# Self and cross attention scores: split fp32 products against plain fp32 products of two heads at once

**Profiler page.** The page is one execution under the profiler, slowest core; times in us unless marked ns, Lnnn a source line. Parts: engine busy times, 40 slices in busy tenths (PEclk is TensorE's granted clock), DMA queues, the critical chain, the costliest instruction groups (busy, mean ns, idle before and its releaser), DMA issues.

```text
span 1056.3 us, 16567 instructions
## 1 busy us (share of the span) xinstructions
PE 968.7 (92%) x5840; PEld 722.4 (68%) x5840; DVE 523.5 (50%) x1861; ACT 503.1 (48%) x1310; POOL 37.3 (4%) x56
## 2 busy tenths in 40 slices
PE   4998999998989999899979989999889899898998
PEld 3765886566658776667856658766666687676676
DVE  2198246576554214594122963466755431148920
ACT  2597213664651024793335962157467210449921
POOL 3000100000000001000000010000000000010000
PEclk9999999697999999999989999998979999999999
DMA  7210313000000020000322003310000000200022
GB/s 238 99 54 2 113 35 133 1 2 1 1 1 1 1 80 1 1 1 2 120 65 81 2 1 120 113 48 2 2 1 2 2 1 0 80 1 1 2 75 75
DMA packets 25398, 41.14 MB, mean 39 GB/s; under 512 B 2496, under 2 KB 18960, under 8 KB 25312
## 3 DMA queue, kind: packets, MB, share of 16 engines
q1 hardware_dynamic: 22656, 33.25, 9.3%
q0 software_dynamic: 912, 3.51, 1.0%
q10 hardware_dynamic: 1744, 3.28, 0.9%
HBM read 38.98 MB, written 1.05 MB: 38 GB/s over the span
## 4 chain that ended last, share of the span: by engine, by line
PE 63%; DVE 23%; issue 7%; ACT 5%; ACTq 1%; POOL 1%; DMA 0%; SPq 0%; DVEq 0%; POOLq 0%
PE bank L726 33%; PE bank L742 10%; DVE masked L1161 8%; PE bank L664 6%; DVE probs L1189 5%; PE bank L715 3%; PE bank L635 3%; PE bank L751 3%; ACT probs L994 2%; PE bank L701 2%; DVE qT L1199 1%; DVE h L1206 1%; PE bank L709 1%; PE bank L627 1%; DVE rsum L1180 1%
## 5 line engine op out<-in xcount | busy, mean ns | idle before, releaser
L994 ACT ACTIVATE probs<-masked,negmax 128x256 f32<-128x256 f32 (+1 forms) x384 | 176.4, 483 | 28.6 <-DVE negmax L1161 28.5
L664 PE MATMUL bank<-ident,probs 128*128 128x128 f32 x976 | 166.7, 299 | 20.4 <-DVE probs L1189 14.5
L664 PEld LDWEIGHTS bank<-ident,probs 128*128 128x128 f32 x976 | 109.1, 147 | 74.4 <-issue 54.7
L902 ACT ACTIVATE probsT<-bank 128x512 f32<-128x512 f32 (+1 forms) x228 | 127.8, 566 | 49.2 <-PE bank L664 48.8
L1161 DVE CUSTOM_DVE_ANT_0 masked<-bank,media 128x256 f32<-128x256 f32 x256 | 97.2, 419 | 64.2 <-PE bank L605 64.2
L726 PE MATMUL bank<-hT,w_gu 128*128 128x256 f32 (+1 forms) x384 | 84.7, 381 | 3.5 <-DVE hT L1143 3.5
L1189 DVE TENSOR_SCALAR probs<-probs,rsum 128x256 f32<-128x256 f32 x256 | 80.9, 358 | 4.6
L726 PEld LDWEIGHTS bank<-hT,w_gu 128*128 128x128 f32 (+1 forms) x384 | 68.0, 179 | 19.1 <-DVE hT L1143 4.0
L605 PE MATMUL bank<-kT,qT 64*128 64x256 f32 x512 | 71.5, 399 | 5.2 <-DVE negmax L1161 4.2
L701 PE MATMUL bank<-probsT,v 128*64 128x256 f32 x512 | 65.4, 400 | 3.4 <-ACT probsT L902 3.4
L1167 DVE TENSOR_REDUCE negmax<-bank 128x2 f32<-128x512 f32 x68 | 45.8, 688 | 45.6 <-PE bank L635 38.1
(11 more groups left out here) (149 smaller groups left out, 1371.2 us busy)
## 6 DMA issues: line engine op xcount, KB each, us to landing
w<-L_W SPq DMA_DIRECT2D x8, 1024.0 KB, 6.5
w_kv<-L_Wkv SPq DMA_DIRECT2D x8, 512.0 KB, 4.7
w_q<-L_Wq SPq DMA_DIRECT2D x4, 1024.0 KB, 7.5
w_o<-L_Wo SPq DMA_DIRECT2D x4, 1024.0 KB, 9.9
w_gu<-L_v_gate SPq DMA_DIRECT2D x2, 688.0 KB, 4.3
w_gu<-L_l_gate SPq DMA_DIRECT2D x2, 688.0 KB, 5.7
w_gu<-L_v_up SPq DMA_DIRECT2D x2, 688.0 KB, 6.9
w_gu<-L_l_up SPq DMA_DIRECT2D x2, 688.0 KB, 8.1
```

The costliest lines, as they stand in the source:

```text
L664: last = tr(PT[:, at:at + P], probs[:, n % PROBS, t, k * P:(k + 1) * P], ident[:, :])
L902: return nc.scalar.activation(dst, src, ACT.Copy, scale=scale)
L994: last = nc.scalar.activation(probs[:, n % PROBS, t, 0:cols], scores, ACT.Exp, bias=negmax[:, n % SMALL, t:t + 1], scale=sign, **summed)
```

**Old kernel.**

| what | value |
|---|---|
| time, median of 3 | 1055.39 us (1053.78 to 1061.71) |
| span of the profiled execution | 1056.3 us |
| TensorE matmuls, busy | 968.7 us (92%), 5840 instructions |
| TensorE weight loads, busy | 722.4 us (68%) |
| VectorE, busy | 523.5 us (50%) |
| ScalarE, busy | 503.1 us (48%) |
| self-attention score matmuls (L627) | 128 instructions, 64 rows |
| cross-attention score matmuls (L635) | 128 instructions, 32 rows |
| paired score matmuls of phases 0 and 4 (L605) | 512 instructions, 64 rows |
| granted TensorE clock, 184 to 242 us and 252 to 312 us | 0.85 and 0.89 of full |

**Computes.**

```python
H = 256; NH = 16; HD = H // NH; CC = 128; CHD = CC // NH
x = rms_norm(hidden_states, ln_in_w)
mixed = jnp.where(vm, x @ v_qkv, x @ l_qkv)
q, k, v = jnp.split(mixed, 3, axis=-1)
q, k, v = (heads(q, NH, HD), heads(k, NH, HD), heads(v, NH, HD))
q, k = apply_rotary(q, k, position_ids, l)
ctx = sdpa(q, k, v, causal=True)
...
ci = rms_norm(hidden_states, ln_post_cross_w)
cq = heads(ci @ cq_w, NH, CHD)
ckv = encoder_outputs @ ckv_w
ck, cv = jnp.split(ckv, 2, axis=-1)
cctx = sdpa(cq, ck, cv, causal=False)
# sdpa: scores = einsum('bhqd,bhkd->bhqk', q * scale, k); softmax; einsum with v
```

**Change tried.** q and k are no longer split. VectorE writes each head's 16 (self) or 8 (cross) columns into a field of 32, so that after the transposes each head lies in its own 32-row quarter; a transposed tile holds four heads. Scores of two heads are issued together, as plain fp32 matmuls of 16 or 8 rows in two different quarters, by the function that phases 0 and 4 already use. In self attention each tile needs two sets of four transposes in place of four.

```diff
             def paired_scores(phase, s, hd):
                 for a in range(2):
                     wait_scores_bank(head_no(phase, s, hd + a))
...
                 for t in range(TT):
                     for a in range(2):
-                        key, r = ("scores", phase, s, hd + a), slice(XD * a, XD * a + XD)
-                        last = mm(bank_of(key)[:, wide(t)], qT[s][r, hd // 2, tok(t)], kT[s][r, hd // 2, :],
-                                  start=True, stop=True, tile_position=(XD * a, 0))
+                        key, n = ("scores", phase, s, hd + a), T
+                        if kind == "x":
+                            q, k, j, r, rows = qT[s], kT[s], hd // 2, XD * a, XD
+                        elif kind == "self":
+                            head, n = head_of(phase, hd + a), (t + 1) * P
+                            q, k, j, r, rows = qs[s], ks[s], head // 4, 32 * (head % 4), SD
+                        else:
+                            q, k, j, r, rows = qc[s], kc[s], (hd + a) // 4, 32 * ((hd + a) % 4), CD
+                        last = mm(bank_of(key)[:, t * T:t * T + n], q[r:r + rows, j, tok(t)], k[r:r + rows, j, 0:n],
+                                  start=True, stop=True, tile_position=(r, 0))
             def scores(phase, s, hd):
-                if kind == "x":
+                if PHASES[phase] != "mem":
                     if hd % 2 == 0:
                         paired_scores(phase, s, hd)
                     return
-                    head = head_of(phase, hd)
-                    j, r = head // 2, slice(64 * (head % 2), 64 * (head % 2) + 64)
-                    for t in range(TT):
-                        n = (t + 1) * P
-                        last = mm(S[:, t, 0:n], qs[s][r, j, t * P:(t + 1) * P], ks[s][r, j, 0:n], start=True, stop=True)
...
                     elif kind == "stackT":
                         if phase == 1:
-                            t, u = i // 4, i % 4
-                            if u < 2:
-                                tiles = [q_tmp[:, buf, 8 * u + 2 * j:8 * u + 2 * j + 2, :, :] for j in range(4)]
-                            else:
-                                tiles = [k_tmp[:, buf, 8 * (u - 2) + 2 * j:8 * (u - 2) + 2 * j + 2, :, :, :] for j in range(4)]
+                            t, which = i // 2, i % 2
+                            tiles = [qk_tmp[:, buf, which, 4 * j:4 * j + 4, :] for j in range(4)]
...
                     elif kind == "rotary":
-                        then(tt(rot_a, rot_a, rot_b, ALU.add))
-                        q, k = rot_a[:, 0, :, :], rot_a[:, 1, :, :]
-                        q2 = q.unsqueeze(2).to_broadcast([P, H, 2, SD])
-                        copy(q_tmp[:, buf, :, 0:2, :].bitcast(F32R), q2)
-                        k2 = k.unsqueeze(2).to_broadcast([P, H, 2, SD])
-                        then(copy(k_tmp[:, buf, :, :, 0, :].bitcast(F32R), k2))
-                        tt(q_tmp[:, buf, :, 2:4, :], q2, q_tmp[:, buf, :, 0:2, :], ALU.subtract)
-                        tt(k_tmp[:, buf, :, :, 1, :], k2, k_tmp[:, buf, :, :, 0, :], ALU.subtract).then_inc(stack_ready, 1)
+                        tt(qk_tmp[:, buf, :, :, 0:SD], rot_a, rot_b, ALU.add).then_inc(stack_ready, 1)
                     elif kind == "qsplit":
-                        ins = ts(qc_raw[s][:, :, :], flat, float(CD) ** -0.5, None, ALU.mult)
-                        ins.then_inc(drained[unit[cq][0]], 1)
-                        wait_drained(dve, cq)
-                        q2 = qc_raw[s][:, :, :].unsqueeze(2).to_broadcast([P, TT * H, 2, CD])
-                        then(copy(qc_tmp[s][:, :, 0:2, :].bitcast(F32R), q2))
-                        tt(qc_tmp[s][:, :, 2:4, :], q2, qc_tmp[s][:, :, 0:2, :], ALU.subtract).then_inc(split_ready, 1)
+                        for t in range(TT):
+                            last = ts(qc_tmp[s][:, t, :, :, 0:CD], heads[:, t], float(CD) ** -0.5, None, ALU.mult)
+                        last.then_inc(drained[unit[cq][0]], 1)
```

More of the change, by code:

```diff
@@ L160, in schedule @@
             s, t = tiles[n - 1]
-            run("stackT", 1, s, 4 * t + 4, 4 * t)
+            run("stackT", 1, s, 2 * t + 2, 2 * t)
     attention(1, H)
@@ L325, in fused_layers @@
             g_act.append(place(f"g_act{s}", [P, KI, T], at=big))
[L326 to L329, removed]
+            qs.append(place(f"qs{s}", [P, 4, T], at=big))
+            ks.append(place(f"ks{s}", [P, 4, T], at=big + 8 * KB))
+            qc.append(place(f"qc{s}", [P, 4, T], at=big))
+            kc.append(place(f"kc{s}", [P, 4, T]))
             vs.append(place(f"vs{s}", [P, TT, H, 32], at=big + 16 * KB))
@@ L348, in fused_layers @@
         rstd = place("rstd", [P, SLOTS, TT])
-        q_tmp = place("q_tmp", [P, 2, H, 4, SD], at=probsT_at)
-        k_tmp = place("k_tmp", [P, 2, H, 2, 2, SD], at=probsT_at + 8 * KB)
+        qk_tmp = place("qk_tmp", [P, 2, 2, H, 32], at=probsT_at)
         rot_a = place("rot_a", [P, 2, H, SD], at=probs_at)
         rot_b = place("rot_b", [P, 2, H, SD], at=probs_at + 2 * KB)
-        kc_tmp = place("kc_tmp", [P, SLOTS, TT * H, 2, 2, CD], at=probsT_at + 8 * KB)
-        qc_tmp = [place(f"qc_tmp{s}", [P, TT * H, 4, CD], at=slot_at[s] + 8 * KB) for s in range(SLOTS)]
-        qc_raw = [place(f"qc_raw{s}", [P, TT * H, CD], at=slot_at[s] + 12 * KB) for s in range(SLOTS)]
+        kc_tmp = place("kc_tmp", [P, SLOTS, TT, 4, 4, 32], at=probsT_at + 8 * KB)
+        qc_tmp = [place(f"qc_tmp{s}", [P, TT, 4, 4, 32], at=slot_at[s] + 8 * KB) for s in range(SLOTS)]
         pos_raw = place("pos_raw", [P, T], I32, at=probsT_at)
@@ L476, in readers_no @@
             return nth[("values", phase, s, i // min(4, heads_of(phase)))]
-        split_no = {step: n + 1 for n, step in enumerate(st for st in vector_order if st[0] in ("ksplit", "qsplit"))}
+        split_no = {step: n + 1 for n, step in enumerate(st for st in vector_order if st[0] == "ksplit")}
         root_no = {step: n + 1 for n, step in enumerate(st for st in vector_order if st[0] in ("stats", "fuse"))}
@@ L597, in paired_scores @@
                     wait_scores_bank(head_no(phase, s, hd + a))
-                if hd % 4 == 0:
-                    wait_drained(pe, ("qproj", phase, s, hd // 4))
-                    wait_drained(pe, ("kproj", phase, s, hd // 4))
+                kind = PHASES[phase]
+                if kind == "x":
+                    if hd % 4 == 0:
+                        wait_drained(pe, ("qproj", phase, s, hd // 4))
+                        wait_drained(pe, ("kproj", phase, s, hd // 4))
+                elif hd == 0:
+                    for u in range(2 * TT):
+                        wait_drained(pe, ("stackT", phase, s, u))
                 for t in range(TT):
                     for a in range(2):
-                        key, r = ("scores", phase, s, hd + a), slice(XD * a, XD * a + XD)
-                        last = mm(bank_of(key)[:, wide(t)], qT[s][r, hd // 2, tok(t)], kT[s][r, hd // 2, :],
-                                  start=True, stop=True, tile_position=(XD * a, 0))
+                        key, n = ("scores", phase, s, hd + a), T
+                        if kind == "x":
+                            q, k, j, r, rows = qT[s], kT[s], hd // 2, XD * a, XD
[6 more added lines that the diff above has]
+                                  start=True, stop=True, tile_position=(r, 0))
                         if t == TT - 1:
@@ L610, in scores @@
             def scores(phase, s, hd):
-                kind = PHASES[phase]
-                if kind == "x":
+                if PHASES[phase] != "mem":
                     if hd % 2 == 0:
@@ L618, in scores @@
                 S = bank_of(key)[:, :].rearrange("p (t k) -> p t k", t=TT)
[L619 to L622, removed]
-                    head = head_of(phase, hd)
-                    j, r = head // 2, slice(64 * (head % 2), 64 * (head % 2) + 64)
-                    for t in range(TT):
-                        n = (t + 1) * P
-                        last = mm(S[:, t, 0:n], qs[s][r, j, t * P:(t + 1) * P], ks[s][r, j, 0:n], start=True, stop=True)
[L628 to L636, removed]
-                else:
[L638 to L643, removed]
+                wait_drained(pe, ("hT", 3, s, 0))
+                wait_drained(pe, ("mem", 3, s, 0))
+                for t in range(TT):
+                    for k in range(KD):
+                        last = mm(S[:, t, :], hT[s][:, 0, k, t * P:(t + 1) * P], kmem[s][:, k, :],
+                                  start=(k == 0), stop=(k == KD - 1))
                 last.then_inc(filled[unit[key][0]], 1)
@@ L832, in _ @@
                         if phase == 1:
-                            t, u = i // 4, i % 4
-                            if u == 0:
+                            t, which = i // 2, i % 2
+                            if which == 0:
                                 pe.wait_ge(stack_ready, nth[("rotary", 1, s, t)])
                             buf = (s * TT + t) % 2
```

(29 more changed lines are left out.)

**Predicted.** TensorE was to bound the time before self attention (VectorE at the last tile) and cross attention, ScalarE and VectorE self attention at full clock. 1055 - 9 + 4, near 1050, less 2 for the clock: 1048 us, range 1035 to 1060.

**Outcome.** The edit cost 2.6% of the run time.

The changed kernel takes 1085.79 us (median of 4, 1082.39 to 1089.83) against 1058.55 us (median of 4, 1053.78 to 1063.12) for the kernel before: a ratio of 1.0265 with a 95% interval of 1.0214 to 1.0315. It is slower by 2.1 to 3.2%. The span of the profiled execution is 1081.2 us against 1056.3. A ratio here is an estimate of its own, with its interval, and can differ by half a per cent from the quotient of the two medians.

What follows compares the result with a forecast made beforehand.

Steps and rivals of the forecast that it cites:

- Saving before self attention, 8.5 us: Before self attention: half the transposes and the last tile's casts and subtractions go, some 4.2 us in each of two iterations.
- The 0.5 us for the shorter split of cross attention: Before cross attention: the shorter split of q gives perhaps 0.5 us, because TensorE's transposes there are in its way anyway.
- A cross pair 0.12 us dearer, 4 us in all: Cross attention: paired scores take 1.07 us against 0.42 per head; with one hand-over less, 4 us more over 32 pairs.
- Self attention level, since TensorE is not what ends last there at full clock: Self attention: paired scores cost nothing, since at full clock the chain of waits lies mostly on ScalarE and VectorE.
- Denser pairs may end the low clock earlier, 2 us off: Attention stages: denser pairs may shorten the low-clock stretch, where a cross head's scores took 0.72 us, not 0.42; 2 us off.
- The way to a slower kernel, 1075 us: Four attention stages: waiting for a second bank stops TensorE, prolonging low clock, 24 us; slower by over 1% given 0.14.

**Why the prediction was wrong.**

The prediction was 1048 us, slightly faster, in a range up to 1060 us. The kernel took 1085.8 us against 1058.6, 27 us more. Two terms of its sum failed: self attention was taken as level and lost 14.6 us, and cross attention was to lose 4 us and lost 19.0.

**The main cause.** A plain fp32 score product holds TensorE nearly four times as long as the split fp32r product that it replaced, and TensorE is what these attention stages mostly wait for. It is two instructions where the other was one, and each takes about twice as long: with 256 columns at full clock they start 0.216 us apart, fp32r ones 0.12 us. The Trainium skill, "FP8 and Floating Point Precision", section "TensorE Precision Notes", says that true fp32 takes four passes through the array. The traces agree: 2 x 0.216 against 0.12 us is 3.6 times.

With q and k rounded to fp32r, so that their low-order part is left out and each product is one such instruction, and everything else of the change in place, the kernel took 1039.8 us: the plain fp32 products cost 46 us (at least 35 between any two executions). Without them a pair of heads, side by side in two quarters of the array, costs what one head cost before (0.43 us at full clock, 0.72 at the low one, in cross attention); with them a pair costs 1.06 and 2.01 us, more than two heads one after the other (0.84 and 1.44). The longer products eat the whole gain of the two quarters, and more than that at the low clock.

**The second cause, the order.** Scores issued for two heads together need a free bank one head earlier. With the order changed alone and the products left as they were, the kernel took 1072.0 us, 14 us more than before, and all of it lay in self attention: 98.3 us before, 114.1 with the order alone, 112.9 with the whole change. TensorE stops, for up to 1.7 us at a time (its weight loads for 1.9), while VectorE empties a group of values (a reciprocal of 1.76 us ahead of the row maximum that would free the bank), and the granted clock fell to its lower level (1.2 GHz) at or after three of the four longest of these stops in the changed kernel (from 207.6, 221.3 and 740.1 us). With VectorE's step moved behind that maximum, the changed kernel took 1063.7 us, 22 us less, while the same move made the kernel before 9 us slower. That the clock carries this loss is not shown: with the step moved, self attention still had 50 us at the low clock, against 48.

The runs make one path from the kernel before to the changed one: the order alone costs 14 us, the pairs side by side in quarters with one fp32r instruction per product and fewer transposes give back 32 (from 1072.0 to 1039.8), and the plain fp32 products cost 46, in all 28 us. These are shares along this path. Both causes act on the same stretches at the low clock, and with the short products the same order did not keep self attention from falling to 91.4 us, so no run gives a share of each that holds without the other.

**Step by step.**

- *Saving before self attention, 8.5 us:* right. The traces show 4.0 and 4.8 us in the two iterations. The 0.5 us for the shorter split of cross attention did not appear in the sum of both iterations (33.4 us between the two stages before, 33.5 after), but the clock differs there: 17.1 to 15.4 us in the first, where it rose from 0.90 to 1.00, and 16.3 to 18.1 in the second, where it fell from 1.00 to 0.81.
- *A cross pair 0.12 us dearer, 4 us in all:* right at full clock, where four heads with values went from 5.96 to 6.22 us, and wrong as the price of the stage. At the low clock two heads with their transposes went from 3.52 to 3.91 us, and TensorE's stop between the two sequences of an iteration (idle for 1.24 us in the first) was not in the sum. The low clock itself lasted longer in cross attention, some 48 us in place of 28. Cross attention lost 19.0 us. The paired form had been read only in the first gated layer, at full clock.
- *Self attention level, since TensorE is not what ends last there at full clock:* this is the step that failed outright. It lost 14.6 us. The statement was true of 207 to 230 us of the trace before and was used for the whole stage, of whose 98.3 us some 28 ran at the low clock, with TensorE in the chain of waits; and the spare time of TensorE rested on having a free score bank in hand, which the pairs used up. The order alone cost these two stages 15.8 us, and the changed kernel's order with fp32r products took 91.4 us there, less than before: the loss hangs on the longer products together with the stops, and this term put both at nothing.
- *Denser pairs may end the low clock earlier, 2 us off:* the sign was wrong. The low clock grew from about 56 to 96 us over the four attention stages, and to 96 us with the order alone.
- *The way to a slower kernel, 1075 us:* its mechanism, a second bank needed earlier, stops, and a longer low clock, is in kind what the runs showed for the order: some 40 us more at the low clock. In self attention the bank was held by VectorE's row maximum behind the reciprocal and not by the exponential. It was given too little weight, and it left out the longer products, the larger part.

**What stays open.** With one instruction per product the stops are still in the trace (TensorE busy 1.15 and 0.83 of 2.5 us), and in that execution the clock stayed at 1.0 behind them. Why it falls after a stop in one kernel and not in the other was not settled. Plain fp32 products with heads scored one at a time, which would have parted the products from the order, were not run. Five score banks took TensorE's waits for the row maximum away (0.2 us in the first self-attention stage against 4.0), but not the loss: they cost a bank of the transposed probabilities and one of the other steps, and with that division the kernel before lost 40 us too.

**What to carry to other kernels.**

A product that is split into two longer instructions can lose more than two row groups side by side gain, as here: compare a pair of heads with the two single heads it replaces, at both levels of the clock that the stage shows, and not only where the new form was found in the trace. Count what a new order of issue holds in hand: grouping two issues shortens the look-ahead by one buffer, and the price is the longest thing that the releasing engine does in between, here 1.76 us and its followers. Before taking an exact form that doubles the instructions, try the same layout with the short one and see whether its precision will do.

**What the runs showed that was not expected.**

- Two fp32r products in two quarters of the array really run side by side: the first two start 0.004 us apart, and four instructions of a pair took 0.43 us at full clock, as long as two of one head before. With both heads in one quarter, as in the kernel with only the order changed, four took 0.66. With the shorter way to the scores, and without the low-order part of q and k, this layout was faster than the split kernel (1039.8 against 1058.0 us beside it, ratio 0.9873 with an interval of 0.9817 to 0.9929) before the plain fp32 products took that back.
- Stages with the most time at the low clock were not those with the least work for TensorE. With one instruction per product TensorE was busy 161.5 of 189.8 us in the four stages and about 37 us were at the low clock; with two it was busy 219.6 of 241.1 us and about 96 us were; busy time is itself longer at the low clock, so this shows no cause.
- The division of the banks matters most to self attention: with two banks in place of three for transposed probabilities (and five for scores, three for other steps) the kernel before took 124.1 us there and not 98.3, although no wait for such a bank stands out in the trace before. The new wait is TensorE's for VectorE's copy of a transposed tile, 5.9 us in the first stage; that it makes up the whole loss is not shown.
